# Linear attention fed by features on partitions, with the layer norm folded into the weights and the reads of the projections

**Profiler page.** The page is one execution under the profiler, slowest core; times in us unless marked ns, Lnnn a source line. Parts: engine busy times, 40 slices in busy tenths (PEclk is TensorE's granted clock), DMA queues, the critical chain, the costliest instruction groups (busy, mean ns, idle before and its releaser), DMA issues.

```text
span 2851.6 us, 76460 instructions
## 1 busy us (share of the span) xinstructions
PE 2703.6 (95%) x28304; PEld 2219.7 (78%) x28304; DVE 1718.0 (60%) x3562; ACT 1384.8 (49%) x3699; POOL 1285.7 (45%) x1627
## 2 busy tenths in 40 slices
PE   8997999999999999995699999999999999999996
PEld 6876878877887778784578888888888888888875
DVE  3434555555555555553667777777777777777764
ACT  3322333333333333332476666666666666666662
POOL 3442111121111211122467776677766776667763
PEclk9998999999999999998799999999999999999998
DMA  4432211111111111112101111111111111111100
GB/s 145 134 99 76 70 47 47 47 47 54 50 47 47 47 53 50 47 39 88 60 24 49 52 54 47 33 47 52 53 47 33 47 54 51 47 33 47 53 25 23
DMA packets 78982, 154.22 MB, mean 54 GB/s; under 512 B 16656, under 2 KB 16656, under 8 KB 78256
## 3 DMA queue, kind: packets, MB, share of 16 engines
q1 hardware_dynamic: 78768, 150.98, 17.1%
HBM read 101.47 MB, written 49.48 MB: 53 GB/s over the span
## 4 chain that ended last, share of the span: by engine, by line
PE 32%; DVE 6%; POOL 5%; issue 5%; ACT 3%; DMA 0%; DVEq 0%; POOLq 0%; ACTq 0%; SPq 0%
PE b_proj L189 21%; PE b_tr L1475 5%; PE b_sim L1493 3%; PE b_av L1516 3%; POOL stage L1128 2%; DVE b_top L1422 1%; ACT stage L1247 1%; DVE b_shift L1427 1%; DVE b_stats L1349 0%; DVE b_f_norm L1385 0%; DVE b_f_q L1306 0%; POOL b_q_inv L1146 0%; DVE b_xt_lo L1398 0%; DVE b_ot_lo L1453 0%; POOL b_o_rstd L1137 0%
## 5 line engine op out<-in xcount | busy, mean ns | idle before, releaser
L1247 ACT ACTIVATE stage<-b_sim,b_shift,b_q_inv 128x121 f32<-128x121 f32 x1024 | 448.7, 448 | 230.8 <-DVE b_shift L1427 228.8
L355 POOL TENSOR_TENSOR a_kv_prev<-a_kv_sum,a_own_head 128x264 f32<-128x264 f32 x96 | 72.2, 772 | 621.8 <-DVE a_kv_sum L458 395.4
L1128 POOL TENSOR_TENSOR stage<-stage,b_inv 128x484 f32<-128x484 f32 x256 | 254.7, 995 | 168.6 <-DVE b_inv L1436 168.6
L189 PE MATMUL b_proj<-b_wo_hi,b_ot_hi 128*128 128x512 f32 x512 | 214.5, 419 | 0.0
L189 PE MATMUL b_proj<-b_wq_hi,b_xt_hi 128*128 128x512 f32 x512 | 214.2, 418 | 0.0
L189 PE MATMUL b_proj<-b_wq_hi,b_xt_lo 128*128 128x512 f32 x512 | 203.2, 397 | 0.0
L1247 ACT ACTIVATION_READ_ACCUMULATOR stage<-b_sim,b_shift,b_q_inv 128x1 f32 x1024 | 203.1, 198 | 0.0
L189 PE MATMUL b_proj<-b_wq_lo,b_xt_hi 128*128 128x512 f32 x512 | 203.0, 397 | 0.0
L189 PE MATMUL b_proj<-b_wo_hi,b_ot_lo 128*128 128x512 f32 x512 | 201.9, 394 | 0.0
L189 PE MATMUL b_proj<-b_wo_lo,b_ot_hi 128*128 128x512 f32 x512 | 201.5, 394 | 0.0
L370 ACT ACTIVATE a_neg<-a_proj 128x512 f32<-128x512 f32 x128 | 76.5, 597 | 232.6 <-PE a_proj L189 232.6
(11 more groups left out here) (198 smaller groups left out, 7554.4 us busy)
## 6 DMA issues: line engine op xcount, KB each, us to landing
a_x_in<-in_x SPq DMA_DIRECT2D x64, 256.0 KB, 2.7
a_x_res<-in_x SPq DMA_DIRECT2D x64, 256.0 KB, 2.6
x_scratch<-a_x_out SPq DMA_DIRECT2D x64, 256.0 KB, 2.0
b_x_in<-x_scratch SPq DMA_DIRECT2D x64, 256.0 KB, 2.6
b_x_res<-x_scratch SPq DMA_DIRECT2D x64, 256.0 KB, 2.8
out<-b_y_out SPq DMA_DIRECT2D x64, 256.0 KB, 2.0
keys_scratch<-c_kt SPq DMA_DIRECT2D x16, 488.0 KB, 6.2
b_kt_stage<-keys_scratch SPq DMA_DIRECT2D x16, 488.0 KB, 4.1
```

Source lines behind the costliest of these rows:

```text
L189: last = pe.matmul(out, a[k], b[k], start=(start and k == 0 and j == 0), stop=(stop and k == n - 1 and j == 2))
L355: pool.tensor_tensor(kv_prev[:, 2 * j:2 * j + 2].rearrange("p g (h c) -> p g h c", h=HG), kv_sum[:, j].unsqueeze(2).broadcast_to([P, 2, HG ...
L1128: pool.tensor_tensor(prob[:, t.pair, heads, 0:KEYS], prob[:, t.pair, heads, 0:KEYS], inv[:, t.pair, heads].unsqueeze(2).broadcast_to([P, 4 ...
L1247: act.activation(prob[:, t.pair, n, 0:KEYS], sim.bank(t, f"sim{g}")[:, (n - 4 * g) * KPAD:(n - 4 * g) * KPAD + KEYS], ACT.Exp, bias=shift[ ...
```

**Timings so far.**

| | before |
|---|---|
| median of 3 runs | 2849.09 us |
| profiled execution, its own time | 2853.33 us |
| span of its trace | 2851.6 us |
| TensorE matmul busy | 2703.6 us (95%) |
| VectorE busy | 1718.0 us (60%) |
| ScalarE busy | 1384.8 us (49%) |
| GpSimd busy | 1285.7 us (45%) |
| mean granted TensorE clock | 0.979 |
| DMA, mean over the span | 54 GB/s |

**Computes.**

```python
def _L0_attn_ref(x, Wq, Wk, Wv, Wp, bp):        # H = 16 heads, CHUNK = 128
    q = x @ Wq.T; k = x @ Wk.T; v = x @ Wv.T
    phi_q = jax.nn.elu(split_heads(q)) + 1.0
    phi_k = jax.nn.elu(split_heads(k)) + 1.0
    vh = split_heads(v)
    kv = jnp.einsum('bhncd,bhnce->bhnde', phi_k, vh)
    ...
    A = jnp.where(mask, jnp.einsum('bhncd,bhnsd->bhncs', phi_q, phi_k), 0.0)
    num = einsum(A, vh) + einsum(phi_q, S_prev)
    den = A.sum(-1) + einsum(phi_q, Z_prev) + EPS
    return (num / den[..., None]) @ Wp.T + bp
x = x + _L0_attn_ref(_layernorm(x, axis=-1), L0_attn_Wq, L0_attn_Wk, L0_attn_Wv, L0_attn_Wp, L0_attn_bp)
x = x + _L0_xattn_ref(_layernorm(x, axis=-1), ctx_1024, ...)
x = x + _L0_ffn_ref(_layernorm(x, axis=-1), L0_ffn_weight, L0_ffn_bias)
```

**Change tried.** The kernel gets `x` a second time, as `x_cols`, laid out by the host so that a tile arrives with its features on the partitions. ScalarE and VectorE split that raw tile into halves; the normalised tile and its four transposes per tile are gone, and with them one of the four users of the transpose banks. The mean is taken out by subtracting from each column of Wq, Wk and Wv the mean of that column: this is done once, in the context phase, by a sum on VectorE, a matmul with a matrix of 1/512 and a subtraction, and the split of these weights comes two steps later. The reciprocal deviation of a token becomes the scale of the ScalarE instructions that read a projection. The feature map was max(q + 1, exp(-relu(-q))) on VectorE, read from PSUM; it becomes relu(q) + exp(-relu(-q)), with relu(q) as one more ScalarE instruction for q and for k, and the sum on VectorE read from SBUF. The statistics of the rows stay as they were.

```diff
         x_in = sb("a_x_in", [P, 2, E])
         stats = sb("a_stats", [P, 2, 6])
         moments = sb("a_moments", [P, 2, 2])
-        half, eps = sb("a_half", [P, 1]), sb("a_eps", [P, 1])
-        rstd = sb("a_rstd", [P, 2, 1])
+        half, eps, minus = sb("a_half", [P, 1]), sb("a_eps", [P, 1]), sb("a_minus", [P, 1])
+        rstd = sb("a_rstd", [P, 4, 2])
         var_eps = sb("a_var_eps", [P, 2, 1])
-        xn = sb("a_xn", [P, 2, E])
+        x_t = sb("a_x_t", [P, 2, KT, P])
         xt_hi = sb("a_xt_hi", [P, 2, KT, P], F32R)
         xt_lo = sb("a_xt_lo", [P, 2, KT, P], F32R)
         neg = sb("a_neg", [P, 2, E])
         expo = sb("a_expo", [P, 2, E])
+        pos = sb("a_pos", [P, 2, E])
         phi_q = sb("a_phi_q", [P, 2, E])
         phi_k = sb("a_phi_k", [P, 4, E])
...
         tr = Ring(t_banks, sem("a_tr_full"), [
-            ("xt", LX, xt_lo_done, 1, 1), ("phi_q", LF, phi_qt_done, 1, 1),
+            ("phi_q", LF, phi_qt_done, 1, 1),
             ("phi_k", LF, phi_kt_done, 1, 1), ("yt", LY, yt_lo_done, 1, 1)])
         proj = Ring(proj_banks, sem("a_proj_full"), [
-            ("out", LW, x_out_done, 1, 1), ("q", LQ, phi_done, 2, 1), ("k", LQ, phi_done, 2, 2), ("v", LQ, v_done, 1, 1)])
+            ("out", LW, x_out_done, 1, 1), ("q", LQ, pos_done, 2, 1), ("k", LQ, pos_done, 2, 2), ("v", LQ, v_done, 1, 1)])
         att_full, num_full, kv_full = sem("a_att_full"), sem("a_num_full"), sem("a_kv_full")
         dve_passed = sem("a_dve_passed")
...
         @block.sync
         def _(sp):
+            sp.dma_start(x_t[:, 0], x_cols[0]).then_inc(xt_loaded[0], 16)
             sp.dma_start(x_in[:, 0], x_tiles[0]).then_inc(x_loaded[0], 16)
             sp.dma_start(bias[:], bp.partition_broadcast(P)).then_inc(consts_loaded, 16)
             next_v = next_w.rearrange("(k p) n -> p k n", p=P)
@@ -285,7 +288,10 @@
                 t = s
                 if t.exists() and not (t.base is None and t.off == 0):
                     if t.after(2):
-                        sp.wait_ge(xn_done, t.count(1, -1))
+                        sp.wait_ge(xt_lo_done, t.count(1, -1))
+                    sp.dma_start(x_t[:, t.pair], x_cols[t.row()]).then_inc(xt_loaded[t.pair], 16)
+                    if t.after(2):
+                        sp.wait_ge(stats_done, t.count(1, -1))
                     sp.dma_start(x_in[:, t.pair], x_tiles[t.row()]).then_inc(x_loaded[t.pair], 16)
                 t = s - LC
                 if t.exists():
...
                 if t.exists():
                     p = t.pair
                     pool.wait_ge(moments_done, t.count(1, 1))
-                    if t.after(2):
-                        pool.wait_ge(xn_done, t.count(1, -1))
                     pool.tensor_tensor(var_eps[:, p], moments[:, p, 1:2], eps[:], ALU.add).then_inc(var_done, 1)
                     pool.wait_ge(var_done, t.count(1, 1))
-                    pool.tensor_tensor(rstd[:, p], var_eps[:, p], half[:], ALU.pow).then_inc(rstd_done, 1)
+                    if t.after(4):
+                        pool.wait_ge(v_done, t.count(1, -3))
+                    pool.tensor_tensor(rstd[:, t.off % 4, 0:1], var_eps[:, p], half[:], ALU.pow).then_inc(rstd_done, 1)
+                    pool.wait_ge(rstd_done, t.count(1, 1))
+                    pool.tensor_tensor(rstd[:, t.off % 4, 1:2], rstd[:, t.off % 4, 0:1], minus[:], ALU.mult).then_inc(neg_rstd_done, 1)
                 if s.base is None and s.off == 1:
                     pool.memset(v_own[:].rearrange("p t g h c -> p (t g h) c")[:, :, D1:DV], 1.0).then_inc(ones_done, 1)
                 t = s - LW
...
             def phi_parts(t, j, name):
                 act.wait_ge(proj.full, proj.filled(t, name))
+                act.wait_ge(neg_rstd_done, t.count(1, 1))
                 if t.after(1):
                     act.wait_ge(phi_done, t.count(2, j - 1))
-                act.activation(neg[:, j], proj.bank(t, name)[:], ACT.Relu, scale=-1.0).then_inc(neg_done, 1)
+                act.activation(neg[:, j], proj.bank(t, name)[:], ACT.Relu, scale=rstd[:, t.off % 4, 1:2]).then_inc(neg_done, 1)
+                act.activation(pos[:, j], proj.bank(t, name)[:], ACT.Relu, scale=rstd[:, t.off % 4, 0:1]).then_inc(pos_done, 1)
                 act.wait_ge(neg_done, t.count(2, j + 1))
                 act.activation(expo[:, j], neg[:, j], ACT.Exp, scale=-1.0).then_inc(expo_done, 1)
             def step(s):
                 t = s - LX
                 if t.exists():
-                    act.wait_ge(tr.full, tr.filled(t, "xt"))
+                    act.wait_ge(xt_loaded[t.pair], t.halves(16, 16))
                     if t.after(2):
                         act.wait_ge(proj.full, proj.filled(t - 2, "v"))
-                    act.activation(xt_hi[:, t.pair], tr.bank(t, "xt")[:].rearrange("p (k c) -> p k c", k=KT), ACT.Copy).then_inc(xt_hi_done, 1)
+                    act.activation(xt_hi[:, t.pair], x_t[:, t.pair], ACT.Copy).then_inc(xt_hi_done, 1)
                 t = s - LF
                 if t.exists():
                     act.wait_ge(tr.full, tr.filled(t, "phi_q"))
...
                     if t.after(2):
                         act.wait_ge(num_full, t.count(2, -2))
                         act.wait_ge(kv_full, kv_items(t - 2))
-                    act.activation(own, proj.bank(t, "v")[:].rearrange("p (a c) -> p a c", c=D1), ACT.Copy).then_inc(v_done, 1)
+                    act.activation(own, proj.bank(t, "v")[:].rearrange("p (a c) -> p a c", c=D1), ACT.Copy, scale=rstd[:, t.off % 4, 0:1]).then_inc(v_done, 1)
             steps(act, step, NTILES, LW)
...
                     dve.wait_ge(kv_prev_done, t.batch(6, 2 * (t.chunk - 1) + j + 1))
                     dve.tensor_tensor(kv_sum[:, j], bank, kv_sum[:, j], ALU.add).then_inc(kv_sum_done, 1)
-            def phi_max(t, j, name, out):
-
+            def phi_sum(t, j, out):
+
+                dve.wait_ge(pos_done, t.count(2, j + 1))
                 dve.wait_ge(expo_done, t.count(2, j + 1))
-                dve.scalar_tensor_tensor(out, proj.bank(t, name)[:], 1.0, expo[:, j], ALU.add, ALU.max).then_inc(phi_done, 1)
+                dve.tensor_tensor(out, pos[:, j], expo[:, j], ALU.add).then_inc(phi_done, 1)
             def step(s):
                 t = s
                 if t.exists():
                     p = t.pair
+                    if t.after(2):
+                        dve.wait_ge(var_done, t.count(1, -1))
                     dve.wait_ge(x_loaded[p], t.halves(16, 16))
                     dve.bn_stats(stats[:, p], x_in[:, p]).then_inc(stats_done, 1)
                     wait_apart(dve, stats_done, t.count(1, 1), dve_passed)
...
                 t = s - LX
                 if t.exists():
                     dve.wait_ge(xt_hi_done, t.count(1, 1))
-                    dve.tensor_tensor(xt_lo[:, t.pair], tr.bank(t, "xt")[:].rearrange("p (k c) -> p k c", k=KT),
+                    dve.tensor_tensor(xt_lo[:, t.pair], x_t[:, t.pair],
                                       xt_hi[:, t.pair].bitcast(F32), ALU.subtract).then_inc(xt_lo_done, 1)
                 t = s - LW
                 if t.exists():
...
                 if t.exists():
                     if t.after(2):
                         dve.wait_ge(tr.full, tr.filled(t - 2, "phi_q"))
-                    phi_max(t, 0, "q", phi_q[:, t.pair])
+                    phi_sum(t, 0, phi_q[:, t.pair])
                 t = s - LQ
                 if t.exists():
                     if t.after(4):
                         dve.wait_ge(kv_full, kv_items(t - 4))
-                    phi_max(t, 1, "k", phi_k[:, t.off % 4])
+                    phi_sum(t, 1, phi_k[:, t.off % 4])
                 for j in range(2):
                     quotient(s - LC, j)
                 for j in range(2):
...
                     dve.wait_ge(yt_hi_done, t.count(1, 1))
                     dve.tensor_tensor(yt_lo[:, t.pair], tr.bank(t, "yt")[:].rearrange("p (k c) -> p k c", k=KT),
                                       yt_hi[:, t.pair].bitcast(F32), ALU.subtract).then_inc(yt_lo_done, 1)
-                t = s
-                if t.exists():
-                    p = t.pair
-                    dve.wait_ge(rstd_done, t.count(1, 1))
-                    if t.after(2):
-                        dve.wait_ge(tr.full, tr.filled(t - 2, "xt"))
-                    dve.tensor_scalar(xn[:, p], x_in[:, p], moments[:, p, 0:1], rstd[:, p], ALU.subtract, ALU.mult).then_inc(xn_done, 1)
             steps(dve, step, NTILES, LW)
...
                 last.then_inc(kv_full, 1)
             def step(s):
-                t = s - LX
-                if t.exists():
-                    pe.wait_ge(xn_done, t.count(1, 1))
-                    transposes(t, "xt", xn[:, t.pair])
                 t = s - LW
                 if t.exists():
                     pe.wait_ge(yt_lo_done, t.count(1, 1))
...
                             act.wait_ge(v_stored[p], t.halves(16))
```

(54 more changed lines are left out.)

**Outcome.** Run time went up by 0.88%.

The changed kernel takes 2873.94 us (median of 6 runs, 2870.7 to 2881.03) against 2848.2 us before: the ratio is 1.0088, with a 95% interval of 1.0073 to 1.0102. It is slower by about 25 us.

What follows compares the result with a forecast made beforehand. The prediction took TensorE's queue to bound the linear attention. From 2849 us it subtracted 23 (transposes) and 2 (phase start) and added 3 (context phase), giving 2827 us; it predicted 2828 us, range 2817 to 2839 us.

Steps and rivals of the forecast that it cites:

- The four transposes of a tile cost TensorE 0.36 us: Linear attention: removing the normalised tile's four transposes frees about 0.36 us of TensorE per tile, 23 us for 64 tiles.
- Only what leaves TensorE's queue counts: Linear attention: TensorE, busy 194.26 of 200 us, sets the pace; other engines' changes count only if a result comes too late.
- A second copy of the k projection on ScalarE: Linear attention: about 0.6 us more before the exponential; the output projection's slack shrinks from 1.6 to 0.6 us but holds.
- The strongest way to the slower side: Linear attention: k chain grows 1.8 us, output projection waits 0.6 us every tile, ending near 2866 us; chance of slower 0.06.
- The banks of the projections come free in time and the added loads find idle DMA: Linear attention: projection banks come free earlier, and the extra 256 KB load per tile finds idle DMA (share 0.16).
- The start of the phase gets 2 us shorter: Linear attention's start: of 6.4 us from first load to first projection, about 2 us should go.
- The context phase, where the means of the weight columns are taken out, pays about 3 us: Context phase: three plain f32 matmuls in a full TensorE queue cost together perhaps 3 us.
- VectorE's room: Context phase: VectorE has room for the added three column sums, means and subtractions.

**Why the prediction was wrong.**

The prediction was 2828 us, faster by 21 us; the measured median is 2873.94 us, slower by 25 us.

The main cause: removing instructions moved TensorE's later code relative to the blocks in which it is loaded. The linear attention runs mostly in a loop of four tiles per turn. In each turn TensorE has gaps in which it waits for nothing that the profile shows ("issue"). Two steps of four now have such a gap inside their small matmuls where one did before, and the gap at the start of a turn doubled, from 0.8 to 1.5 us. A turn went from 67.84 to 70.12 us, and the loop lost 28.7 us. It is the place of the code and not the work: with waiting instructions put ahead of TensorE's work, and nothing else changed, the changed kernel took 2829.76 us (0.9941 of the kernel before), its gaps inside a turn gone and a turn at 65.78 us; and the kernel before, moved to a bad place in the same way, took 2894.21 us with 70.58 us per turn. With 62 of the 64 added loads left out the changed kernel still took 2869.99 us, so it is not their traffic. That the gaps are waits for loads of code is read from three things: in TensorE's stream the gaps inside the steps stand 512 instructions apart, two blocks of 256, in both kernels; a 16 KB packet of instructions starts just ahead of the gaps (near 694.1 and 711.2 us after, 735.3 us before); and a turn loads 11.1 such packets where it loaded 10.0.

Step by step:

- The four transposes of a tile cost TensorE 0.36 us: right in one step, a little high in another. Between the starts of two output projections a step without any gap takes 16.73 us before (757.97 to 774.70 us) and 16.37 us after (352.13 to 368.50 us); the step ahead of it in the turn takes 16.72 us (741.25 to 757.97 us) and 16.48 us (335.65 to 352.13 us). Over a turn the saving is about 1.4 us, an estimate from the turns without gaps below.
- Only what leaves TensorE's queue counts, and the other engines only where a result comes too late: this step failed. It left out a third source of waiting, the supply of instructions, and the sum has no term for it. The trace before had it already, as gaps of 0.8 and 1.0 us per turn with the releaser "issue", at no semaphore. The change turned 1.8 us of them per turn into about 4.4 us (42.6 us in 9.7 turns), more than the 1.4 us that it saved. With 0.3 us of a new wait (next point) this makes 1.5 us per turn, where the turn grew by 2.3 us. The rest is in no wait that the profile lists, and its cause stays open; moving the code of the kernel before by 163 instructions, with the same work, also added some 0.6 us per turn beyond its listed waits.
- A second copy of the k projection on ScalarE makes the chain up to the low half of y (the layer's output is split into two halves before it is projected) 0.6 us longer, and the output projection, which needs that half, keeps a slack of 0.6 us: nearly. In three steps of four the output projection did not wait. In the step with the first chunk of a sequence, whose numerators are 1 us shorter, it waited 0.32 us in every turn; I had read the slack from another step. The strongest way to the slower side that I named, this wait in every tile, was therefore not what happened.
- The banks of the projections come free in time and the added loads find idle DMA: right. TensorE waits for no bank in the loop, and leaving 62 of the 64 loads out made 4 us (2869.99 against 2873.94 us), with runs of the two that overlap.
- The start of the phase gets 2 us shorter: it did not. From the issue of the first load to the first projection it took 9.08 us before and 8.93 us after. ScalarE took the high half of the first tile at 232.04 us, but VectorE's order puts the statistics of the second tile ahead of the low half of the first, and these statistics waited for a load queued behind the new ones:

```profile
...
232.04 0.63 ACT L391 ACTIVATE a_xt_hi<-a_x_t 128x512 fp32r<-128x512 f32 x1 [16.77 <-DMA a_x_t<-in_x_cols]
...
236.56 0.69 DVE L484 BATCH_NORM_STATS2 a_stats<-a_x_in 128x6 f32<-128x512 f32 x1 [2.78 <-DMA a_x_in<-in_x]
...
237.50 0.66 DVE L490 TENSOR_TENSOR a_xt_lo<-a_x_t,a_xt_hi 128x512 fp32r<-128x512 f32 x1
...
238.31 0.77 PE L189 MATMUL a_proj<-wq_hi,a_xt_hi 128*128 128x512 f32 x1 [12.82 <-DVE a_xt_lo L490]
...
```

- The context phase, where the means of the weight columns are taken out, pays about 3 us: it paid 5.0 us between the two traces (over three traces of each code the first load of the linear attention was issued at 222.1 to 224.4 us and at 228.1 to 229.4 us). The three matmuls ran as six of about 0.64 us each, but TensorE also waited 4.0 us for the column sums, which I had called covered by VectorE's room; a sum took 3.8 us (rows of the column sums' tile: durations min/median/max in ns, then what waited for it):

```profile
...
L874 DVE TENSOR_REDUCE c_col_sum<-stage x3: 3805/3824/3829, 47.3 to 100.9; 128x512 f32<-128x2048 f32 x3
...
  PE c_col_mean L935: 4.0, 3
...
```

With code moved so that no gap is left inside a turn in either kernel, the change is worth about what the transposes cost, less the new wait: a turn takes 65.78 us against 66.83 us, 1.05 us less, after 0.3 us have gone to the wait on the low half of y. For the 16 turns' worth of tiles that is some 17 us, an estimate, where the prediction counted 23 us.

**What to carry to other kernels.**

Where the profile gives "issue" as the releaser of gaps that come back at the same instruction of a loop, count the instructions to them: if the distances are multiples of one number, and packets of the instruction queue start just ahead of the gaps, suspect that the engine waits for its code, and move the code to see. Here an edit upstream that on balance removed work from TensorE moved these gaps and lost more by them than it saved. A change of a per cent in a long unrolled or looped stream of small matmuls should be judged with the code at a second place too: here the same work spanned 2845 to 2894 us before the change and 2830 to 2874 us after it, the filling included. The one remedy that the runs tried is filling ahead of the phase, where the engine idles anyway; it is not free, and 147 filling instructions delayed the first work by 7.2 us. A loop with a shorter body is another that the last section suggests; no run tried it.

**What the runs showed of the hardware that was not expected.**

- A code load that comes late cost TensorE 0.8 to 1.9 us inside a turn, and in the loops of these six kernels this came only where two block starts lay in one stretch of small matmuls, the first of them 42 to 132 instructions behind its start. In one step of the kernel before the first lay only 29 instructions behind it, and in one of that kernel moved by 33 instructions only 9, and no gap followed. That the load of a block begins only when the one before is entered is my reading of this; which engine a code packet belongs to is not in the rows, so it stays argued.
- A shorter loop was not loaded again. The loop of the cross attention, four tiles in 89.0 us, has 1,358 TensorE instructions by the same count. From 1600 to 2500 us of the kernel before, ten of its turns, the instruction queue that had brought 100 packets in 680 us of the linear attention brought 2 (queue: packets, MB, share of 16 engines):

```profile
...
q8 instruction: 2, 0.03, 0.0%
...
```

This suggests that the length of the loop decides whether its code is loaded anew in each turn, from somewhere between 1,358 and 2,192 instructions on; no run looked for the place.

- ScalarE's instructions that read a projection became 0.09 us longer when their scale was taken from SBUF instead of a constant: 597 ns before, 688 ns after for the same 128x512 tile. The Trainium skill's page "ScalarE: Activation LUTs", section "What ACT_TABLE_LOAD costs", gives about 93 ns for each such operand, and the trace agrees. The line of the costliest groups before:

```profile
...
L370 ACT ACTIVATE a_neg<-a_proj 128x512 f32<-128x512 f32 x128 | 76.5, 597 | 232.6 <-PE a_proj L189 232.6
...
```

and after:

```profile
...
L380 ACT ACTIVATE a_neg<-a_proj,a_rstd 128x512 f32<-128x512 f32 x128 | 88.0, 688 | 206.9 <-PE a_proj L189 206.9
...
```

- The low half of x, a subtraction on VectorE, took 0.69 us when one operand came from PSUM and on average 0.975 us with both in SBUF (39 of them, 500 to 1180 us). The long ones, about 1.27 us, overlap a GpSimd addition, but some of 0.69 us do so too, so the cause is not shown. VectorE's row of a long one in order of time:

```profile
...
700.92 1.29 DVE L490 TENSOR_TENSOR a_xt_lo<-a_x_t,a_xt_hi 128x512 fp32r<-128x512 f32 x1 [1.77 <-ACT a_xt_hi L391]
...
```

and GpSimd's:

```profile
...
700.36 1.29 POOL L357 TENSOR_TENSOR a_x_bias<-a_x_res,a_bias 128x512 f32<-128x512 f32 x1
...
```

It was off the critical path here.
